# An edge sum's destinations loaded beside the last store of the counting stage, in the space of the count codes

**Profiler page.** How to read it: one execution, slowest core, us unless ns; L and a number is a source line. 1 busy time by engine, 2 the same in 40 slices (tenths; PEclk the granted TensorE clock), 3 DMA queues, 4 the chain that set the end, 5 groups by cost and what they waited for, 6 DMA issues and landing times.

```text
span 3538.4 us, 114817 instructions
## 1 busy us (share of the span) xinstructions
PE 3093.2 (87%) x38568; PEld 2873.9 (81%) x38568; DVE 2386.6 (67%) x6286; ACT 1585.2 (45%) x2164; POOL 2122.3 (60%) x2436
## 2 busy tenths in 40 slices
PE   0228999999999999889999979999999889999995
PEld 0127988888888888778888879999999789999995
DVE  8679998988888888689999673333333433333335
ACT  0122677778999999689999550000000400000000
POOL 5771345455666666444444257777777777777774
PEclk9869999999999999999999879999999999999998
DMA  3521455555666666578888439999999499999995
GB/s 86 145 18 44 162 200 203 201 219 223 242 242 242 242 242 242 216 225 253 253 252 253 131 117 386 393 396 383 400 391 385 176 358 398 387 388 398 383 394 222
DMA packets 234014, 928.09 MB, mean 262 GB/s; under 512 B 46723, under 2 KB 146193, under 8 KB 178030
## 3 DMA queue, kind: packets, MB, share of 16 engines
q1 hardware_dynamic: 182559, 846.33, 63.9%
q0 software_dynamic: 51392, 80.97, 8.0%
HBM read 676.56 MB, written 250.56 MB: 262 GB/s over the span
## 4 chain that ended last, share of the span: by engine, by line
PE 40%; POOL 18%; issue 17%; DVE 13%; DMA 6%; DVEq 5%; ACT 1%; ACTq 0%; POOLq 0%; SPq 0%
PE ps L1124 28%; POOL msg L1286 13%; PE ps L1147 8%; DVE union L815 5%; DMA msg<-y_tab,idx 4%; POOL abuf L1228 3%; DVE union L929 3%; PE ps L1116 3%; DVE abuf L942 2%; DVEq L942 2%; DVEq L470 2%; POOL union L1228 1%; PE ps L1084 1%; DMA abuf<-in_x_dram 1%; PE ps L1203 1%
## 5 line engine op out<-in xcount | busy, mean ns | idle before, releaser
L1286 POOL DMA_INDIRECT msg<-y_tab,idx x1512 | 1612.8, 1067 | 920.1 <-issue 469.3
L1124 PE MATMUL ps<-union,abuf 128*128 128x192 bf16 x14112 | 1205.8, 248 | 15.9 <-DVEq L786 10.2
L1124 PEld LDWEIGHTS ps<-union,abuf 128*128 128x128 f16 x14112 | 1173.2, 99 | 18.9 <-issue 10.6
L1416 ACT ACTIVATE abuf<-ps 128x784 f16<-128x784 f32 x1152 | 949.1, 824 | 261.7 <-PE ps L1147 236.9
L815 DVE TENSOR_TENSOR union<-lane,union 128x1568 f16<-128x1568 f16 (+1 forms) x1384 | 912.2, 711 | 8.2 <-PE ps L1147 4.9
L1124 PE MATMUL ps<-early,abuf 128*128 128x195 bf16 x7154 | 809.3, 249 | 0.0
L1124 PEld LDWEIGHTS ps<-early,abuf 128*128 128x128 f16 x7154 | 641.9, 99 | 92.1
L1147 PE MATMUL ps<-union 128*128 128x98 f16 (+2 forms) x4192 | 661.3, 287 | 56.9 <-DVE union L815 55.9
L1392 ACT ACTIVATE idx<-src_g 128x7 int32 (+1 forms) x216 | 44.4, 206 | 1255.8 <-PE ps L1116 1228.1
L807 DVE TENSOR_TENSOR acc<-acc,ps 128x64 f32 (+1 forms) x1015 | 225.3, 222 | 409.4 <-DVE acc L807 239.6
L1194 PE MATMUL ps<-union 128*64 128x128 f32 x7280 | 458.5, 278 | 24.2 <-ACT union L1434 19.6
(11 more groups left out here) (231 smaller groups left out, 1342.2 us busy)
## 6 DMA issues: line engine op xcount, KB each, us to landing
abuf<-a_dram SPq DMA_DIRECT2D x288, 1568.0 KB
a_dram<-abuf SPq DMA_DIRECT2D x72, 3136.0 KB
union<-in_edge_attr_dram SPq DMA_DIRECT2D x728, 160.0 KB, 3.1
msg<-y_tab,idx POOLq DMA_INDIRECT x1512
y_tab<-union SPq DMA_DIRECT2D x28, 336.0 KB, 2.2
abuf<-in_x_dram SPq DMA_DIRECT2D x28, 224.0 KB, 3.7
y_tab<-early SPq DMA_DIRECT2D x7, 682.5 KB, 5.6
out_dram<-union SPq DMA_DIRECT2D x2, 800.0 KB, 3.5
```

Of the source, the lines that this page charges most:

```text
L1124: last = nc.tensor.matmul(ps[:, bank, 0:3 * width_of[r]], abuf[:, buffer, hi * P:(hi + 1) * P], ycols[r][:, hi, :], start=hi == 0, stop=hi ...
L1286: pool.indirect_dma_start(msg[:, s, 0:3 * width_of[r]], None, y_tab[r], bass.IndirectOffsetOnAxis(ap=idx[:, s:s + 1], axis=0)).then_inc(ga ...
L1416: A.activation(abuf[:, j, :].rearrange("p (h w d) -> p w h d", w=WPB, d=WD) [:, w:w + 2, :, :], ps[:, w % 4:w % 4 + 2, 0:WIN].rearrange("p ...
```

**Starting point.**

- median of 3 runs: 3540.97 us (3540.76 to 3543.51)
- the profiled execution: 3540.19 us, its span 3538.4 us
- TensorE busy, whole span: 3093.2 us (87%)
- VectorE busy: 2386.6 us (67%)
- ScalarE busy: 1585.2 us (45%)
- GpSimd busy: 2122.3 us (60%)
- TensorE idle between round 0's last dense product and the first transpose: 14.71 us
- VectorE's clear of half the sums (L912), at 1490.44: 5.29 us

**Reference program.**

```python
def _L0_gnn_ref(x, src, dst, W_fc, b_fc, W_res, b_res):
    agg = jax.ops.segment_sum(x[src], dst, num_segments=n)
    deg = jax.ops.segment_sum(jnp.ones_like(dst, dtype=x.dtype), dst, num_segments=n)
    mean = agg / jnp.maximum(deg, 1.0)[:, None]
    h = jnp.concatenate([x, mean], axis=-1) @ W_fc + b_fc
    h = jax.nn.relu(h)
    h = h + x @ W_res + b_res
    return h
...
def _general_conv(x, edge_attr, src, dst, Wm, bm, We, be, Ws, bs):
    msg = x[src] @ Wm + bm + edge_attr @ We + be
    agg = jax.ops.segment_sum(msg, dst, num_segments=x.shape[0])
    return agg + x @ Ws + bs
...
x = _layernorm(x + _L0_gnn_ref(x, src, dst, ...), axis=-1)
h = jax.nn.relu(_general_conv(x, edge_attr, src, dst, Wm1, bm1, We1, be1, Ws1, bs1))
x = _layernorm(x + _general_conv(h, edge_attr, src, dst, Wm2, bm2, We2, be2, Ws2, bs2), axis=-1)
```

**Modification.** SyncE's load of the destinations is taken out. ScalarE issues it instead, after its last copy of counts and once the last one-hots are made, into the part of `union` that held the codes (later the edge sum's `hot_e`). VectorE clears its half of the sums between the two last reductions of round 0, as soon as the store of that half of `abuf` has landed, and casts the destinations before it waits for the other store and ends the round. SyncE's loads of the edge features no longer wait for `round_done` and `s_pc`, only for the last one-hots.

```diff
--- before.py
+++ after.py
@@ -117,6 +117,7 @@
     D0, D1 = B0 * P, END * P
     REG, (RUNS, CSTEPS) = regions(), runs()
     BACK = max(k for _, _, _, k, _ in RUNS)
+    COUNTED = sum(windows * k for _, _, windows, k, _ in RUNS)
     CG = -(-CSTEPS // P)
     HIS = BLOCKS
     WIN = HIS * WD
@@ -296,12 +297,12 @@
         assert CH * VC <= 512 and GP * (2 * TC + 2) <= 512 and 2 * GP < SG <= 3 * GP and CG <= 4 * CH and CW // 2 <= TW
 
         dst_e = easf[:, 0:EG * GROUPS].rearrange("p (g j) -> p g j", j=EG)
-        dst_rows = easf[0:TP, EG * GROUPS:EG * GROUPS + TW]
+        dst_rows = union[0:TP, EB * EG * (D + P // 2):EB * EG * (D + P // 2) + TW]
         feats = union[:, 0:EB * EG * D].rearrange("p (s c) -> p s c", s=EB)
         mark_e = union[:, EB * EG * D:EB * EG * (D + P // 2)].bitcast(F16).rearrange("p (s j c) -> p s j c", s=EB, c=P)
         hot_e = union[:, EB * EG * (D + P // 2):EB * EG * (D + P // 2 + P)].rearrange("p (s j c) -> p s j c", s=EB, c=P)
         sums_e = af[:, :].rearrange("p (b c) -> p b c", c=P)
-        assert EB * EG * (D + P // 2 + P) <= UNION and EG * GROUPS + TW <= YW0 and HIS == BLOCKS
+        assert EB * EG * (D + P // 2 + P) <= UNION and TW <= EB * EG * P and EG * GROUPS <= YW0 and HIS == BLOCKS
         FB = 512 // D
         FOLDS = -(-BLOCKS // FB)
 
@@ -876,8 +877,12 @@
                         to = acc[:, END - 2 + j, :]
                         V.tensor_tensor(to, to, part_d[:, j, :], ALU.add).then_inc(s_add[0], 1)
                         dve.wait_ge(s_add[0], ADDED + G + 1 + j)
-                    for j in range(2):
-                        dve.wait_ge(stored[j], 16 * (ITERS + 1))
+                        if j == 0:
+                            dve.wait_ge(stored[0], 16 * (ITERS + 1))
+                            step(V.memset(sums_e[:, 0:HALF, :], 0.0))
+                    dve.wait_ge(s_lde, 32)
+                    step(V.tensor_copy(dst_rows, dst_rows.bitcast(I32)), "dst_e")
+                    dve.wait_ge(stored[1], 16 * (ITERS + 1))
 
                 if r:
                     for first, end in ((0, GI), (GI, ITERS))[0:1 + (GI < ITERS)]:
@@ -909,9 +914,6 @@
                 if r:
                     continue
 
-                step(V.memset(sums_e[:, 0:HALF, :], 0.0))
-                dve.wait_ge(s_lde, 32)
-                step(V.tensor_copy(dst_rows, dst_rows.bitcast(I32)), "dst_e")
                 dve.wait_ge(s_pc, 1 + 2 * BC + BE)
                 step(V.tensor_tensor(twofold[:, :], ident[:, 0:D], ident[:, D:P], ALU.add))
                 dve.wait_ge(e_zero, 1)
@@ -1417,6 +1419,10 @@
                                                  [:, w:w + 2, :, :],
                                                  ps[:, w % 4:w % 4 + 2, 0:WIN].rearrange("p w (h d) -> p w h d", d=WD),
                                                  ACT.Copy).then_inc(evacd, 2)
+                    act.wait_ge(made, COUNTED // HB)
+                    dst_tiles = dst.rearrange("(p c) -> p c", p=TP)
+                    act.dma_start(dst_rows[0:WHOLE, :].bitcast(I32), dst_tiles[0:WHOLE, :]).then_inc(s_lde, 16)
+                    act.dma_start(dst_rows[WHOLE:TP, :].bitcast(I32), dst_tiles[WHOLE:TP, :]).then_inc(s_lde, 16)
                 more = load(ENG.Activation, PATH - P, 1, MORE)[0]
                 with act.If(more > 0):
                     with act.Fori(0, more) as i:
@@ -1543,11 +1549,8 @@
                                 sp.dma_start(a_dram[j][bass.ds(i + b0 // 2, 1), :, :, :]
                                              .rearrange("b u p c -> p (b u) c"),
                                              abuf[:, j, :].rearrange("p (u c) -> p u c", u=2)).then_inc(stored[j], 16)
-                    sp.wait_ge(round_done, 1)
-                    sp.dma_start(dst_rows[0:WHOLE, :].bitcast(I32), dst_tiles[0:WHOLE, :]).then_inc(s_lde, 16)
-                    sp.dma_start(dst_rows[WHOLE:TP, :].bitcast(I32), dst_tiles[WHOLE:TP, :]).then_inc(s_lde, 16)
+                    sp.wait_ge(made, COUNTED // HB)
                     sp.wait_ge(s_path_in, 64)
-                    sp.wait_ge(s_pc, len(jobs))
 
                     ea = edge_attr.rearrange("(g p j) d -> g p (j d)", p=P, j=EG)
                     with sp.Fori(0, ESTEPS // (EB * TURNS)) as i:
```

**After the run.** The edit hardly moved the run time (-0.27%).

The changed kernel takes 3531.43 us (median of 8 runs, 3529.79 to 3533.34) against 3541.44 us before (8 runs): 10.0 us less, a ratio of 0.9973 with a 95% interval of 0.9964 to 0.9982. The profiled execution has a span of 3531.3 us against 3538.4. Busy times are the same to within 2 us on every engine (TensorE 3093.6, VectorE 2388.2, ScalarE 1585.1, GpSimd 2120.9), so the time came out of waiting, not out of work.

The account below looks back on a forecast made before the run. The prediction took a chain of transfers and hand-offs, not an engine, to bound the end of the counting stage. The bank clear moves from 1508.88 to about 1501.4, so 3541.0 - 7.5 = 3533.5 us, between 3530.5 and 3537.0.

Parts of the forecast that it names:

- a better overlap of the two transfers: End of the counting stage: if store and destination load overlapped better than forecast, the whole kernel would take 3531 us.
- the landing of the load: End of the counting stage: destinations, sharing the DMA engines with the last store, land near 1490.5 to 1491.5, against 1498.16 before.
- the delay by the moved clear: Last dense product: VectorE's half of the clear, moved there, delays the last reduction by about 1 us, off the path.
- bound by a chain of transfers and hand-offs: End of the counting stage: store (11.18 us), round's end, load (8.71), cast (1.84), transposes and copies bound it, no engine.
- two transfers at once cost each other their sum: Last store and destination load: together they need roughly 6.8 + 5.3 us of the DMA engines; the store lands near 1493.2.
- VectorE's clear would be worth nothing by itself: VectorE's half of the clear: under the load before, under the last dense product now, so moving it gains nothing by itself.
- the early edge features would save nothing: Start of the edge loop: the first eight 160 KB features were not what the first edge product waited for; no saving.
- slow the load's tail: End of the counting stage: the early edge features, queued behind the store, may slow the load's end; no size given.
- the branch of the store and GpSimd's clear is close behind: Before the edge loop: store at 1493.2, 1.1 us to the round's end, GpSimd's 5.32 us clear, ending near 1499.6.
- the three transfers would serialise: Before destinations land: 11.2 + 8.7 + 4.4 us in series, bank clear about 1511.7, kernel 3543.8 us; slower given 0.03.

**Why the forecast came near and two of its terms were wrong.**

The main cause of the measured 10.0 us: the cast of the edge sum's destinations starts 11.98 us after the issue of round 0's last store instead of 21.50 us, because the destinations are now loaded beside that store, during the last dense product, and their cast no longer waits for the end of the round or for VectorE's clear behind it. With the load and the cast early and the clear left late, one execution had the bank clear 24.64 us after the store's issue, against 32.13 before and 22.55 in the changed kernel: load and cast together carry 7.5 us, the moved clear 2.1. From the cast to the bank clear that opens the edge loop everything keeps its length (10.6 us in both kernels), so the loop starts 9.54 us earlier, ends 9.54 us earlier, and the median falls from 3541.44 to 3531.43 us. The forecast was 3533.5 us, in a range of 3530.5 to 3537.0, with 7.5 us at the bank clear; the 3531 that it named for a better overlap of the two transfers is what came. Its two wrong terms, the landing of the load and the delay by the moved clear, pulled in opposite directions, so that the forecast missed the bank clear by only 2 us is partly luck.

- That the stretch was bound by a chain of transfers and hand-offs and not by an engine: right. Busy times did not move; a store of 11.18 us, a load of 8.71 us and the hand-offs between them were replaced, in the chain of waits, by VectorE's own clear, reduction and cast.
- That the load would share the engines with the store and land 1490.5 to 1491.5: wrong, and this is the term that made the sum 2 us too small. ScalarE's queue issued the load 0.81 us ahead of SyncE's store, and the load had the engines alone until 1480 us (0.87 MB) and the larger part of them for the next 4 us (0.72 against 0.61 MB): 1.59 of its 1.60 MB were moved by 1484 us. With VectorE's clear put back behind the round's end, the cast could start 9.52 us after the store's issue, which is 1486.3 us on the changed kernel's scale, with the load landed: 4.2 us or more ahead of the forecast. Issued from the same queue but 0.66 us behind the store, the load held the cast until 16.16 us after the store's issue and the bank clear came 4.1 us later. Loaded by SyncE from the queue of the store itself, it held the cast until 20.0 us, and the median was 3537.7 against 3539.8 us before. So the order of the issues is worth about 4 us here, and the store's queue costs about 4 more, but these 4 are not the queue's alone: there the edge features follow the load directly, and 0.87 MB of the queue's traffic, most of it theirs, moved in the 5.2 us before the load's landing. How the 4 us divide was not tried. With the load issued behind the store from ScalarE's queue, features moved beside the load's last bytes as well.
- That two transfers at once cost each other their sum: right for the store, which took 15.5 to 15.9 us in three runs beside the load instead of 11.18 alone. GpSimd's clear, which waits for it, started at 1492.88 us, where 1.1 us behind a landing at 1493.2 had been forecast, and ended at 1498.2 and not 1499.6.
- That VectorE's clear would be worth nothing by itself: right. Moved alone, it left the time at 3542.22 us in both kernels (ratio 1.0003); with load and cast early it is worth 2.1 us at the bank clear. But the prediction went on to call the clear and the reduction behind it off the path, delayed by about 1 us, and that step is wrong. The clear began 1.36 us after the addition ahead of it and took 5.30 us, so the last reduction moved from 1485.54 to 1487.90 us, by 2.4, and set the start of the cast, which the load would have allowed 2.46 us earlier.
- What the prediction did not say is that the load's early issue is worth nothing by itself either. With the early load alone, and clear and cast left behind the round's end, the kernel took 3541.4 us (ratio 1.0001): the store landed 4.7 us later beside the load, and the 5.3 us clear that used to be hidden under the load stood in the open. The cast, taken ahead of the store's landing and of the clear, is what turns the early load into a gain, and the moved clear completes the 10 us.
- That the early edge features would save nothing: right. With them held back until the transposes were done, the bank clear and the first edge product came at 22.58 and 27.80 us after the store's issue, against 22.55 and 27.77. That they might slow the load's tail: not in the changed kernel, where the load was done before they moved. With the load in SyncE's own queue they did move ahead of its landing at 1495.20 us: 673 packets with 0.87 MB from 1490 us on, the engines 98% busy at 93 GB/s between 1490 and 1492.
- That the branch of the store and GpSimd's clear is close behind: right, closer than forecast. In the changed kernel ScalarE's copies end at 1498.04 and GpSimd's clear at 1498.2 us, and with the features held back the bank clear was released by GpSimd's clear, at the same 22.58 us after the store's issue. So a still earlier cast should bring next to nothing unless the store landed earlier too. No run tested this: where the cast came 2.46 us earlier, VectorE's own late clear ended last.
- That the three transfers would serialise and make the kernel slower: no run showed it. With all three in SyncE's queue the bank clear still came 1.5 us earlier than before.

On the sharing itself, the Trainium skill, "DMA: Bandwidth & Descriptors", section "Queues, rings and completion order", says that each DMA engine goes round its queues a packet at a time. The run with the load behind the store agrees once both queues were at work: 1.31 MB of the one and 1.20 MB of the other in 6 us. The first microseconds do not show such turns: in the changed kernel 0.63 MB of the load and nothing of the store moved between 1478 and 1480 us, although the store had been issued at 1476.79; alone, in the kernel before and issued at 1476.75, it moved at 383 GB/s in the same window. The same page, "Rules for kernel authors", says that spreading transfers over the issuing engines gives no more bandwidth. That agrees with the store's 15.5 us beside the load, close to the 16.5 us that its own 11.18 and the load's estimated 5.3 us make; what the second queue did change was when the load landed, 3.9 us of the cast's start, with the features' part in it.

**What to carry to other kernels.**

When a transfer is moved earlier, ask what had been hidden under its wait: that work comes into the open unless it is moved or reordered too. Here the early load alone measured zero and so did the moved clear, while the early load with its cast put ahead of the clear was worth 7.5 us, and the moved clear then 2.1 more. Where two transfers meet, issue the one with the longer chain behind it first, and look at what follows it in its queue; here 1.5 us of lead at the issue were worth 4 us at the start of the edge loop. The other transfer's loss of about 4 us did not count, as its own chain, with GpSimd's clear, ended level with the first. Before calling a small piece of work off the path, place its end against the new arrival of what it precedes, not the old one.

**What the runs showed of the hardware that was not expected.**

- A transfer issued 0.81 us ahead of another on a different queue had the engines to itself for the first half of its bytes (0.87 MB against none, then 0.72 against 0.61 MB), and the other way round when it was issued 0.66 us behind (0.13 against 1.78 MB in the first 6 us).
- VectorE sat 1.37 us in "issue" ahead of its moved clear, the same in every kernel that has it there, although the store it waits for had been issued about 19 us before. With the clear behind the round's end and only the load early, the same clear had 1.28 us of "issue" ahead of it, so it is not peculiar to the new place. In the changed kernel's chain this is more than the reduction and addition behind it (0.37 and 0.24 us). Its cause was not tried.
- TensorE's granted clock made no difference to the end of ScalarE's copies. With the clear put back the transposes ran at 1.00 (2.4 GHz), TensorE having been idle for 2.7 us before them; in the changed kernel, after 5.2 us of idle, they ran at 0.50 (1.2 GHz) for most of their length. ScalarE's 25 copies of them took 6.24 and 6.25 us.
